# Values products of eight heads in a row, spare TensorE products, and fewer output loads in a two-attention kernel

## What was changed

The values products of the second attention run as two bursts of eight heads (`pv_pairs`) in place of four of four; the first attention keeps its four. The probabilities get a third buffer group, so ScalarE waits for the values products of three groups before, not two. Stages of the two attentions get steps of their own (`PLAIN`). TensorE runs spare products of two bf16 identity tiles, 256 columns each, into a shifted bank that nobody reads: 34 at step -16, 60 at step -10, and four in each of the steps 0 to 28 that have no other dense stage. The output image is laid out so that four loads in place of eight fetch an item's output and denominators; the value and output weights are ordered to match on the host. The masks move into a part of x2 that is free at that time, and their load is split in two.

```diff
@@ -50,20 +50,29 @@
 ITEMS = 2 * B
 V_ROW = 544
 NEAR = 3
+GROUPS = 3
 
 
...
+SPARE = {-16: 34, -10: 60}
+SPARE_SCORES = 4
+SPARE_END = 29
+
 
 
 def x_piece(n):
...
@@ -102,7 +112,7 @@
     m.qs = [sb(f"q_stack{r}", [P, H, T], BF16) for r in range(STACKS)]
     m.ks = [sb(f"k_stack{r}", [P, H, T], BF16) for r in range(STACKS)]
     m.v = [sb(f"v_ext{r}", [P, TT, V_ROW]) for r in range(STACKS)]
-    m.pt = sb("probs_t", [P, 2, Q, 2 * T])
+    m.pt = sb("probs_t", [P, GROUPS, Q, 2 * T])
 
     m.a_stats = sb("a_bn_out", [P, TT, 6])
     m.a_mv = sb("a_mean_var", [P, TT, 2])
...
@@ -189,14 +199,16 @@
 LAST_STEP = 16 * (ITEMS - 1) + 96
 
 
-AT = dict(a_bn=-29, a_aggr=-28, a_rstd=-27, a_norm=-25, xT=-23, q=-21, k=-18, v=-16,
+AT = dict(a_bn=-29, a_aggr=-28, a_rstd=-27, a_norm=-24, xT=-23, q=-21, k=-18, v=-17,
           cos_q=-21, sin_q=-21, cos_k=-18, sin_k=-18, take_v=-13,
           split_q=-18, split_k=-16, store_q=-15, store_k=-12, load_q=-12, load_k=-8,
-          tau=16, shift_split_soft=17, shift_split_plain=18, excess=20, shift=24, load_shift=24,
-          pass2=29, pv=36, take_out=49, store_out=50, load_out=53, invert=57, store_rden=57, load_rden=60,
-          xb=64, normalise=65, proj=71, residual=72, f_bn=72, f_aggr=73, f_rstd=75, f_norm=76,
-          fxT=78, gu0=82, gu1=84, gu2=86, up0=83, up1=84, up2=86, hid0=85, hid1=87, hid2=88,
-          down=90, f_residual=92, store_x=92)
+          tau=16, shift_split_soft=17, shift_split_plain=18, excess=20, shift=23, load_shift=24,
+          pass2=30, pv=36, pv_pairs=40, take_out=49, store_out=50, load_out=53, invert=57, store_rden=57, load_rden=60,
+          xb=66, normalise=65, proj=71, residual=72, f_bn=72, f_aggr=73, f_rstd=75, f_norm=76,
+          fxT=78, gu0=82, gu1=84, gu2=86, up0=83, up1=84, up2=87, hid0=85, hid1=87, hid2=89,
+          down=91, f_residual=92, store_x=92)
+PLAIN = dict(a_bn=-30, a_norm=-25, v=-16, take_v=-14, store_k=-13, load_q=-13, shift_split_plain=20, shift=22,
+             load_shift=23, load_rden=61, xb=67, f_aggr=72, up1=85, hid1=89, down=92)
 LATE = ("xb", "proj", "residual", "f_bn", "f_aggr", "f_rstd", "f_norm", "fxT", "gu0", "gu1", "gu2", "up0", "up1", "up2",
         "hid0", "hid1", "hid2", "down", "f_residual", "store_x")
 
@@ -213,7 +225,8 @@
     if n == 1 and what in SECOND:
         return SECOND[what]
     nearer = min(16, 4 * (n - B + 1)) if n >= B and what in LATE else 0
-    return 16 * n + AT[what] - nearer
+    at = AT[what] if is_soft(n) else PLAIN.get(what, AT[what])
+    return 16 * n + at - nearer
 
 
 TURNS = {what: {turn(n, what): n for n in range(ITEMS)} for what in AT}
@@ -222,6 +235,13 @@
 def due(step, what):
 
     return TURNS[what].get(step)
+
+
+def spare_products(step):
+
+    if step in SPARE:
+        return SPARE[step]
+    return SPARE_SCORES if 0 <= step < SPARE_END and not any(dense_uses(step)) else 0
 
 
 DENSE_USES = ("q", "k", "v", "fxT", "shift", "gu0", "gu1", "gu2", "xT", "down", "proj")
...
@@ -794,22 +814,22 @@
 
             def store_out(n):
                 sp.wait_ge(ot_ready, n + 1)
-                wait(sp, oc_loaded, n * (Q * SEM))
-                wait(sp, den_loaded, n * (Q * SEM))
+                wait(sp, oc_loaded, n * (2 * SEM))
+                wait(sp, den_loaded, n * (2 * SEM))
                 for g in range(2):
-                    sp.dma_start(o_image[:, :, g, :, :].rearrange("i c d t -> (i c) d t"), m.ot[:, g, :])\
+                    sp.dma_start(o_image[g].rearrange("i c d t -> (i c d) t"), m.ot[:, g, :])\
                       .then_inc(ot_stored, SEM)
 
             def load_out(n):
                 sp.wait_ge(ot_stored, (n + 1) * (2 * SEM))
                 wait(sp, rden_ready, n)
-                for i in range(Q):
-                    src = o_image[i, 2:4, :, 0, :].rearrange("c g (s t) -> (c g) s t", t=32)
-                    sp.dma_start(m.den[32 * i:32 * i + 32, :], src).then_inc(den_loaded, SEM)
+                for c in range(2):
+                    src = o_image[:, :, 2 + c, 0, :].rearrange("g i (s t) -> (g i) s t", t=32)
+                    sp.dma_start(m.den[64 * c:64 * c + 64, :], src).then_inc(den_loaded, SEM)
                 wait(sp, ocn_ready, n)
-                for i in range(Q):
-                    src = o_image[i, 0:2, :, :, :].rearrange("c g d t -> (c g d) t")
-                    sp.dma_start(m.oc[32 * i:32 * i + 32, :], src).then_inc(oc_loaded, SEM)
+                for c in range(2):
+                    src = o_image[:, :, c, :, :].rearrange("g i d t -> (g i) d t")
+                    sp.dma_start(m.oc[64 * c:64 * c + 64, :], src).then_inc(oc_loaded, SEM)
 
             def store_rden(n):
                 sp.wait_ge(rden_ready, n + 1)
...
@@ -845,7 +865,8 @@
                 if step == ONCE["wb"]:
                     sp.dma_start(m.wb[:, :], io["wb"]).then_inc(wb_loaded, SEM)
                 if step == ONCE["masks"]:
-                    sp.dma_start(m.cc[:, CC["mask"]:], io["consts"][:, CC["mask"]:]).then_inc(masks_loaded, SEM)
+                    sp.dma_start(m.cc[:, CC["invk"]:], io["consts"][:, CC["invk"]:CC_COLS]).then_inc(masks_loaded, SEM)
+                    sp.dma_start(m.co[:, :], io["consts"][:, CC_COLS:]).then_inc(masks_loaded, SEM)
                 if step == ONCE["wf"]:
                     sp.dma_start(m.wf_int[:, :], io["wf"]).then_inc(wf_loaded, SEM)
                 if (n := due(step, "load_shift")) is not None:
...
@@ -1151,7 +1172,7 @@
                 n, h = divmod(step, H)
                 if 0 <= n < ITEMS:
                     reduce_head(n, h)
-                if step == -4:
+                if step == AT["a_aggr"] + 1:
                     dve.wait_ge(ident_loaded, SEM)
                     dve.tensor_copy(m.ident_b[:, :], ident).then_inc(ident_cast, 1)
                 if step == ONCE["cast_masks"]:
...
@@ -1261,10 +1282,10 @@
 
             def probs(n, j):
                 g, i = divmod(j, Q)
-                wait(act, pv_done, n * Q + g - 1)
+                wait(act, pv_done, n * Q + g + 1 - GROUPS)
                 act.wait_ge(shifted_ready, n * H + j + 1)
                 size = 2 * T if is_soft(n) else T + P
-                act.activation(m.pt[:, g % 2, i, 0:size], shifted_banks[:, j % 2, 0:size],
+                act.activation(m.pt[:, (n * Q + g) % GROUPS, i, 0:size], shifted_banks[:, j % 2, 0:size],
                                ACT.Exp if is_soft(n) else ACT.Relu,
                                scale=SCALE if is_soft(n) else 1.0).then_inc(probs_ready, 1)
 
...
@@ -1476,9 +1497,13 @@
                     for i in range(Q):
                         ins = pe.matmul(out_bank[32 * i:32 * i + 32, at + skip:at + T],
                                         v_windows(v, kt)[:, Q * g + i, :],
-                                        m.pt[:, g % 2, i, kt * T:(kt + 1) * T - skip],
+                                        m.pt[:, (n * Q + g) % GROUPS, i, kt * T:(kt + 1) * T - skip],
                                         start=(g == 0 and kt == 0), stop=(kt == TT - 1), skip_group_check=True)
                 ins.then_inc(pv_done, 1)
+
+            def spare():
+
+                pe.matmul(shifted_banks[:, 1, 0:T], m.ident_b[:, :], twice(m.ident_b, P), start=True, stop=True)
 
             def sum_bias():
                 pe.wait_ge(wvo_loaded, SEM)
@@ -1488,6 +1513,7 @@
                 pe.matmul(out_bank[:, D:2 * D], m.wb[:, WB["bvc"]:WB["bvc"] + D], m.wb[:, WB["o"]:WB["o"] + D],
                           start=True, stop=True).then_inc(bias_summed, 1)
 
+            pe.wait_ge(ident_cast, 1)
             for step in range(FIRST_STEP, LAST_STEP):
                 n, h = divmod(step, H)
                 if 0 <= n < ITEMS:
@@ -1496,8 +1522,6 @@
                     pass1(n, h)
                 if step == ONCE["sum_bias"]:
                     sum_bias()
-                if step == 16:
-                    pe.wait_ge(ident_cast, 1)
                 for use, n in dense_uses(step):
                     if use == "xT":
                         transpose_x(n)
@@ -1515,14 +1539,20 @@
                         down(n)
                     else:
                         gate_and_up(n, int(use[2:]))
+                for i in range(spare_products(step)):
+                    spare()
                 n, j = divmod(step - AT["pass2"], H)
                 if 0 <= n < ITEMS:
                     pass2(n, j)
                 n, g = divmod(step - AT["pv"], H)
-                if 0 <= n < ITEMS and g % Q == 0:
+                if 0 <= n < B and g % Q == 0:
                     if n == 0 and g == 0:
                         pe.wait_ge(bias_ready, 2)
                     pv(n, g // Q)
+                n, g = divmod(step - AT["pv_pairs"], H)
+                if B <= n < ITEMS and g % (2 * Q) == 0:
+                    pv(n, g // Q)
+                    pv(n, g // Q + 1)
                 if step == 16 * ITEMS + 50:
                     pe.wait_ge(flag_step, 2)
```

(40 more changed lines are left out.)

## What the kernel has to compute

```python
x = x + attn_a(layernorm(x))   # 16 x 256 x 128, 16 heads of 8, rope, softmax
x = x + ffn(layernorm(x))      # hidden 384: down(silu(gate(x)) * up(x)), int weights times 1/127
x = x + attn_b(layernorm(x))   # 16 heads of 8, causal, sparsemax in place of softmax
x = x + ffn(layernorm(x))      # the same weights
```

## Where the time went without the edit

| | |
|---|---|
| time, median of 3 | 655.92 us |
| the profiled execution's own time | 643.88 us |
| its span | 640.5 us |
| its mean granted TensorE clock | 0.967 |
| busy TensorE, VectorE, ScalarE, GpSimd | 92%, 76%, 66%, 61% |
| granted clock, 24 to 32 us and 48 to 56 us | 0.53, 0.50 |
| granted clock, 64 us to 600 us | 0.99 to 1.00 |
| values products (L1477), 2048 | 124.1 us busy |
| VectorE reduction of one softmax head (L1072), mean | 681 ns |
| DMA queue of the loads and stores, share of 16 engines | 46.7% |

### One profiled run, no edit

The page is one execution under the profiler, slowest core; times in us unless marked ns, Lnnn a source line. Parts: engine busy times, 40 slices in busy tenths (PEclk is TensorE's granted clock), DMA queues, the critical chain, the costliest instruction groups (busy, mean ns, idle before and its releaser), DMA issues.

```text
span 640.5 us, 18862 instructions
## 1 busy us (share of the span) xinstructions
PE 590.4 (92%) x6534; PEld 443.4 (69%) x6534; DVE 488.8 (76%) x1421; ACT 425.6 (66%) x1057; POOL 389.5 (61%) x824
## 2 busy tenths in 40 slices
PE   2579989999999999999899999999999999999993
PEld 2245546777766767766677788788888888888763
DVE  2388868888888888987677887887888888888423
ACT  2014756777787777787677677677776776676871
POOL 5755555666777666666676665577666666663322
PEclk9676999999999999999899999999999999999998
DMA  3587656665566644454544543343444534440000
GB/s 98 125 255 166 158 138 149 147 159 147 138 159 163 150 122 121 126 135 124 123 129 106 133 107 99 94 108 97 125 98 108 119 101 112 121 109 24 19 11 20
DMA packets 74383, 75.90 MB, mean 118 GB/s; under 512 B 10988, under 2 KB 68908, under 8 KB 69676
## 3 DMA queue, kind: packets, MB, share of 16 engines
q1 hardware_dynamic: 74284, 74.64, 46.7%
HBM read 46.86 MB, written 23.33 MB: 110 GB/s over the span
## 4 chain that ended last, share of the span: by engine, by line
PE 66%; DVE 10%; issue 8%; POOL 5%; ACT 5%; DMA 3%; SPq 2%; ACTq 0%; POOLq 0%; DVEq 0%
PE banks L1477 13%; PE banks L1455 8%; PE banks L1431 8%; PE banks L1408 7%; PE banks L1347 6%; PE banks L1434 3%; PE banks L1399 3%; PE banks L1400 2%; DVE top L1078 2%; PE banks L1440 2%; PE banks L1379 2%; ACT probs_t L1267 2%; PE banks L1438 2%; PE banks L1436 2%; PE banks L1458 2%
## 5 line engine op out<-in xcount | busy, mean ns | idle before, releaser
L1267 ACT ACTIVATE probs_t<-banks 128x512 f32<-128x512 f32 (+1 forms) x512 | 276.5, 551 | 104.8 <-PE banks L1455 55.2
L1072 DVE TENSOR_REDUCE neg_shift<-banks 128x2 f32<-128x512 f32 x256 | 167.0, 681 | 33.8 <-PE banks L1431 31.0
L1477 PE MATMUL banks<-probs_t,v_ext 128*32 128x256 f32 (+1 forms) x2048 | 124.1, 360 | 0.0
L1431 PE MATMUL banks<-k_stack,q_stack 72*128 72x256 bf16 x512 | 103.5, 287 | 17.8 <-DMA k_stack<-k_image 6.3
L1077 DVE MAX8 top<-banks 128x8 f32<-128x128 f32 x256 | 74.5, 291 | 43.6 <-PE banks L1440 41.8
L1078 DVE MAX8 top<-banks 128x8 f32<-128x256 f32 x256 | 106.2, 415 | 0.0
L1455 PE MATMUL banks<-q_stack,k_stack 75*128 75x256 bf16 x512 | 99.6, 276 | 0.6 <-DMA q_stack<-neg_shift_rows 0.5
L963 POOL TENSOR_TENSOR hidden<-up_tanh,gate_half 128x256 f32<-128x256 f32 x96 | 69.5, 727 | 42.9 <-DVE up_tanh L1118 42.0
L1431 PEld LDWEIGHTS banks<-k_stack,q_stack 72*128 72x128 bf16 x512 | 41.8, 100 | 62.0 <-DVE neg_shift L1072 36.5
L1477 PEld LDWEIGHTS banks<-probs_t,v_ext 128*32 128x32 f32 x2048 | 53.6, 109 | 43.6 <-issue 12.5
L1434 PE MATMUL banks<-k_stack,q_stack 123*128 123x128 bf16 x256 | 57.1, 223 | 7.6 <-DVE top L1078 3.3
(11 more groups left out here) (106 smaller groups left out, 1334.1 us busy)
## 6 DMA issues: line engine op xcount, KB each, us to landing
q_stack<-q_image SPq DMA_DIRECT2D x96, 192.0 KB
k_stack<-k_image SPq DMA_DIRECT2D x96, 192.0 KB
q_image<-qk_parts SPq DMA_DIRECT2D x32, 192.0 KB, 2.3
k_image<-qk_parts SPq DMA_DIRECT2D x32, 192.0 KB, 2.4
q_image<-qk_parts SPq DMA_DIRECT2D x32, 128.0 KB, 2.2
o_image<-out_t SPq DMA_DIRECT2D x32, 128.0 KB, 2.4
out_compact<-o_image SPq DMA_DIRECT2D x64, 32.0 KB, 1.9
rdenominators<-r_image SPq DMA_DIRECT2D x16, 128.0 KB, 2.4
```

Source lines behind the costliest of these rows:

```text
L1072: dve.tensor_reduce(m.nm[:, n % STACKS, h, :], scores.rearrange("p (q k) -> p q k", q=TT), AX.X, ALU.max, negate=True).then_inc(reduced, 1)
L1267: act.activation(m.pt[:, g % 2, i, 0:size], shifted_banks[:, j % 2, 0:size], ACT.Exp if is_soft(n) else ACT.Relu, scale=SCALE if is_soft(n ...
L1431: ins = pe.matmul(scores[:, qt * T:(qt + 1) * T], qs[0:STACK, h, qt * P:(qt + 1) * P], ks[0:STACK, h, :], start=True, stop=True)
L1477: ins = pe.matmul(out_bank[32 * i:32 * i + 32, at + skip:at + T], v_windows(v, kt)[:, Q * g + i, :], m.pt[:, g % 2, i, kt * T:(kt + 1) * T ...
```

## Expected

The prediction took TensorE to bound the kernel nearly everywhere. It summed 4 us and 4 us, from merged bursts and spare products net of their costs, to 8 us less: 648.0 us, range 640 to 656.

## Measured

New time over old: 0.9725, so faster.

The changed kernel takes 629.04 us, the median of 4 runs (628.77 to 629.83), against 653.6 us (644.49 to 655.93) for the kernel before beside it: the ratio is 0.9725, 95% interval 0.9678 to 0.9773. The ratio is taken over undisturbed runs alone, so it is not the quotient of these two medians. The scatter differs too: the kernel before spreads over 11 us, the changed one over 1.1 us.

What follows compares the result with a forecast made beforehand.

Steps and rivals of the forecast that it cites:

- The output loads: First attention: halving the loads that fetch an item's output was held to be off the path and to save nothing.
- Merging two bursts of four heads: Second attention: each merged pair of values bursts saves 0.12 to 0.2 us of overhead; 32 pairs save 4 to 6 us.
- waits for VectorE: Second attention: a 1.7 us burst drains the two score banks, so VectorE holds TensorE, adding 1 to 2 us to 3.3.
- The sum: Whole kernel: 4 us and 4 us make 8 us less, giving 648 us.
- The spare products: Start of the kernel: extra products raise the clock before the first scores and hold it between them, saving 3 to 6 us.
- the long block: Start of the kernel: the block of 60 spare products may delay the first scores and give back 1 to 2 us.
- the steps ahead of the second pass: Start: these 29 steps, and pairs and projections from 54 to 58.7 us, run at full clock: 3 to 6 us less.

## Review

### Why the prediction was wrong

The prediction was faster, at 648 us with a range of 640 to 656; it came to 629.04 us. The direction held, the size did not, and the parts that made it up were mostly others than it named. An item below is one batch row in one of the two attentions, a softmax item in the first and a sparsemax item in the second; the steady items are 20 to 27.

**The output loads were called off the path, worth nothing.** This is the step that failed, and the main cause of the measured outcome. With the four loads alone put into the kernel before, the time fell from 647.91 to 635.22 us (ratio 0.975, interval 0.9663 to 0.9836). With eight loads put back into the changed kernel it rose from 629.04 to 639.63 us. The output itself is needed late, and to that extent the prediction read it rightly. But SyncE issues all transfers in order: eight loads held it for 4.5 us in most softmax items, four for 2.5, and behind them stood the next item's key loads. From 64 us on TensorE stood 9.0 us at item starts for them, and not at all after the change. The waits of before showed them, 7.3 us as "issue" ahead of the score products and 1.7 put down to VectorE; the prediction gave them no term. A wait can also take the clock with it: with eight loads put back, TensorE stood 3.07 us until 112.56, and the granted clock was 0.51 for the 3.4 us after.

That the order in SyncE is the cause, and not a slower journey of the keys beside eight smaller transfers, shows in the times at which they landed. From the issue of an item's first key load to the landing of its last part it takes 5.6 us in the kernel before and 5.6 in the changed one (medians over items 3 to 19), 5.5 with eight loads put back, 5.8 with four loads alone. In the kernel before the scores start 0.1 us after that landing, in the changed one 2.3 us. Putting the key loads ahead of the eight output loads did not help, though: no key wait was left at an item start, but the time was 665.94 us. The denominators came late instead, VectorE stood 49.8 us for them, and SyncE stood 4.6 us for the key image to land.

**Merging two bursts of four heads was to save 0.12 to 0.2 us each, less 1 to 2 us of waits for VectorE, 4 us in all.** The timelines give 0.23 us each, 7.4 us for 32. The sum missed more than that, because the steps at which the stages run (the stage table) were given no price. A steady item took 17.6 us before, 18.2 with merged bursts under the stage table of before, 17.9 with the new table and bursts of four, and 16.7 with both. A wait did come with the merged bursts under the table of before, but it was for ScalarE's probabilities (7.0 us from 64 us on, against 2.2 in the changed kernel) and not the one for VectorE that the prediction feared (2.5 us in both). Both parts together, with the third probabilities group and without spare products, took the kernel from 635.22 us (before with four loads) to 625.18, about 10 us, measured on two chips. In the two traces 6.8 us of this lie in items 20 to 31, and 4.1 us lie ahead of item 0's output, where the granted clock from 56 to 64 us was 0.50 in the one execution and 1.00 in the other. The third group alone was not tried.

**The spare products were to bring 3 to 6 us, less 1 to 2 for the long block.** They cost 3.9 us: without them the changed kernel took 625.18 us. That they raise the clock was right (1.00 from 24 to 32 us against 0.53), and so was that the steps ahead of the second pass get shorter: item 1's last scores begin 2.3 us sooner than without them. But the prediction took that for gained, and it was given back at once. Item 2's keys were loaded at the same time with and without (issued at 50.20 and 50.31 us, landed at 57.50 and 56.80), TensorE stood 1.35 us for them, and item 2's scores begin at 57.59 us against 57.52. And the clock was not held: TensorE waited 0.76 us for VectorE's reductions until 52.01 and 0.86 us for the second pass's shift rows until 54.13, the clock was 0.79 from 52 to 56 us and 0.50 from 56 to 64, and the first burst of values took 1.94 us instead of 1.07. The Trainium skill, page TensorE: Matmul & The Clock Gate, section What's actually happening, says that the gate follows how busy TensorE has lately been; the traces agree, as the clock is half in stretches that come after such waits. Where in the start the half-clock stretch lies was read from one execution of each kernel; the kernel before with four loads, which has no spare products, also had 0.50 from 56 to 64 us.

**The sum began too high.** It took 8 us off 655.92 us, the median of three runs of the kernel before. Beside the later kernels the same kernel took 646.6 us (25 runs on one chip) and 647.91 (7 runs on another), so some 8 of the 19 us by which the prediction was off lie in its starting point and in no part of the change. Measured against those medians the change is worth about 18 us, as the ratio of 0.9725 has it too, and not the 27 us between 655.92 and 629.04.

By parts: 647.9, less 12.7 for the loads, less 10.0 for merged bursts with their table, plus 3.9 for the spare products, is 629.1. The three steps lead from one measured kernel to the next, so they must add up; the runs of the kernel before scatter over 16 us on one chip, and the first two terms are not known to better than some us.

### What to carry to other kernels

An engine that only issues transfers is an engine with its own budget: count what its issues take per period, and look at what stands behind a transfer in its order, not only at who needs the transfer. Idle time that the profile calls "issue" at the head of a repeated unit is worth reading as a late load until shown otherwise. Price a schedule table with the bursts it was made for, since each of the two can be a loss alone. A faster clock in a stretch that ended at a late load gained nothing here: ask when the next unit's data land before paying for it. And time the kernel before over enough runs to know its scatter before a forecast is added up from it.

### What the runs showed of the hardware

Issuing one transfer mostly held SyncE for 0.36 to 0.8 us, with no sign that its size mattered: mostly 2.7 us for four loads of 4 KB each and 1.3 for two of 8 KB, and in the new output layout 2.5 us for four of 32 KB and 1.2 for two of 64 KB. So two transfers in place of four gave back half the time at the same bytes.

A key stack (three loads of 192 KB) had mostly landed 5.5 to 5.8 us after its first load was issued, whether eight or four output loads went ahead of it; with the output loads right behind it, it was 7.3.

In some kernels TensorE's clock fell in mid-kernel behind a wait: to 0.51 from 113.0 to 116.4 us after 3.07 us idle (eight loads put back), to 0.50 from 307.8 to 311.0 us after 1.66 us idle (the kernel before). In the first, the values burst behind the wait took 1.93 us instead of 1.07.

The kernels scatter by very different amounts: 639.41 to 655.23 us for the kernel before in 25 runs on one chip, 635.08 to 646.45 with eight loads put back, against 628.77 to 629.83 for the changed kernel and 624.68 to 625.70 without spare products. Late key loads are not the whole of it: before with four loads alone still gave 631.12 to 641.95, and two kernels with four loads and hardly a late key from 64 us on gave 638.86 to 643.14 (four-head bursts) and 641.43 to 648.57 (table of before). In the kernel before the scatter goes with the clock: the five shortest of the 25 runs have a mean granted clock of 0.965 to 0.975, the five longest 0.937 to 0.954. Which of the two brings the other is not shown.

TensorE's clock fell from full to half between 16 and 60 us in the kernel before, in the changed one and in the one without spare products; the spare products only shifted when.
